# A seventeenth column for epsilon, more copies of keys and values, and another order in the linear-attention phase of a fused fp32 block

**Profiler page.** One profiled execution on the slowest core, in us unless ns is written; L12 is line 12 of the kernel. 1 busy time (PEld: TensorE's weight loads), 2 busy tenths in 40 slices (PEclk: granted clock), 3 DMA queues, 4 the chain that ended last, 5 costly groups with the idle time before them and its releaser, 6 DMA issues.

```text
span 3283.7 us, 84999 instructions
## 1 busy us (share of the span) xinstructions
PE 3166.6 (96%) x25436; PEld 2431.2 (74%) x25436; DVE 2714.0 (83%) x8373; ACT 2151.3 (66%) x5372; POOL 2563.2 (78%) x2892
## 2 busy tenths in 40 slices
PE   5999999789999999999999999999999999999998
PEld 3666666457777777777777777777777777777777
DVE  5999999677878777777777788888888888888885
ACT  3555555447767676767676766776767676767674
POOL 3888888677777777777777777888888888888884
PEclk8999999999999999999999999999999999999999
DMA  6211111100000000000000001111111111111111
GB/s 217 74 44 44 45 45 44 42 11 26 26 25 24 24 24 24 24 24 24 24 24 24 25 25 33 37 37 38 37 38 37 38 38 38 39 38 39 38 37 30
DMA packets 153074, 125.03 MB, mean 38 GB/s; under 512 B 22580, under 2 KB 149032, under 8 KB 152368
## 3 DMA queue, kind: packets, MB, share of 16 engines
q1 hardware_dynamic: 146352, 110.67, 11.1%
q10 hardware_dynamic: 6272, 8.93, 0.9%
HBM read 77.51 MB, written 42.02 MB: 36 GB/s over the span
## 4 chain that ended last, share of the span: by engine, by line
PE 78%; DVE 10%; issue 7%; POOL 2%; ACT 1%; DVEq 1%; DMA 0%; SPq 0%; ACTq 0%; POOLq 0%
PE bank L539 27%; PE bank L735 19%; PE bank L743 10%; PE bank L546 7%; PE bank L708 7%; PE bank L687 6%; DVE shared L1061 2%; DVE a_den L1050 1%; DVE z L1016 1%; DVE a_den L1048 1%; DVE a_moments L1005 1%; DVE a_moments L1081 1%; DVE shared L1042 1%; DVE gated L1076 1%; DVEq L363 0%
## 5 line engine op out<-in xcount | busy, mean ns | idle before, releaser
L735 PEld LDWEIGHTS bank<-zT,W 128*128 128x128 f32 x5632 | 667.1, 192 | 137.3 <-issue 134.9
L539 PE MATMUL bank<-WQKV,xT 128*128 128x512 f32 x1536 | 744.5, 607 | 5.6 <-DVE rotary_work L1115 4.4
L1302 POOL TENSOR_TENSOR rnorm<-clamped,HALF 128x8 f32<-128x8 f32 x256 | 420.4, 1642 | 413.0 <-DVE clamped L1132 406.5
L735 PE MATMUL bank<-zT,W 128*128 128x128 f32 x5632 | 671.0, 275 | 13.8 <-issue 11.8
L1315 POOL TENSOR_TENSOR shared<-shared,share_of 128x512 f32<-128x512 f32 x512 | 584.8, 1170 | 62.1 <-DVE shared L1167 62.1
L904 ACT ACTIVATE shared<-shared,negmax 128x256 f32<-128x256 f32 x1024 | 505.6, 495 | 26.4 <-DVE negmax L1151 24.6
L539 PEld LDWEIGHTS bank<-WQKV,xT 128*128 128x128 f32 x1536 | 263.6, 191 | 217.4 <-issue 214.5
L1129 DVE TENSOR_REDUCE sums<-rotary_work 128x8 f32<-128x512 f32 x256 | 175.6, 686 | 288.7 <-ACT rotary_work L874 284.4
L1167 DVE COPY_PREDICATED shared<-BEYOND,shared 128x256 f32<-128x256 int32 x512 | 404.3, 801 | 0.0
L1151 DVE CUSTOM_DVE_ANT_0 shared<-bank,MASK 128x256 f32<-128x256 f32 x1024 | 365.7, 420 | 0.3 <-issue 0.3
L1325 POOL TENSOR_TENSOR shared<-shared,IDENT 128x256 f32<-128x256 f32 x512 | 362.1, 728 | 0.0
(11 more groups left out here) (144 smaller groups left out, 6669.3 us busy)
## 6 DMA issues: line engine op xcount, KB each, us to landing
X<-xl_rows SPq DMA_DIRECT2D x128, 128.0 KB, 2.3
X<-in_x SPq DMA_DIRECT2D x64, 128.0 KB, 2.1
x_tiles<-ax SPq DMA_DIRECT2D x64, 128.0 KB, 1.7
xl_rows<-axl SPq DMA_DIRECT2D x64, 128.0 KB, 1.7
XS<-xl_rows SPq DMA_DIRECT2D x128, 64.0 KB, 2.4
xm_rows<-X SPq DMA_DIRECT2D x128, 64.0 KB, 1.6
xs<-xm_rows SPq DMA_DIRECT2D x128, 64.0 KB, 1.8
xl_rows<-X SPq DMA_DIRECT2D x64, 128.0 KB, 1.7
```

Source lines behind the costliest of these rows:

```text
L539: mm = nc.tensor.matmul(held(tile, key)[:, 0:cols], lhsT[c], rhs[c], start=(c == 0), stop=(c == len(lhsT) - 1))
L735: mm = nc.tensor.matmul(held(tile, key)[:, k * P:(k + 1) * P], W1[:, tile.l, c, at:at + P], zT[:, c], start=(c == 0), stop=(c == KC - 1))
L1302: G.tensor_tensor(rnorm[q][:], clamped[q][:], HALF[:].to_broadcast((P, LH)), ALU.pow).then_inc(done[f"root_{key}"], 1)
```

**Old kernel.**

| | us |
|---|---|
| three timed runs | 3281.27, 3281.30, 3283.43 (median 3281.3) |
| the profiled execution | 3285.55 |
| its span, first to last instruction | 3283.7 |
| first and last a_mod of a tile (L1284) start at | 73.91 and 636.15 |
| phase L's first load is issued at | 637.27 |

**Task.**

```
h = layernorm(x) * (1 + ca) + sa                    # per sequence
q, k = elu(h @ Wq.T + bq) + 1, elu(h @ Wk.T + bk) + 1
v = h @ Wv.T + bv                                   # 16 heads of 16 columns
step t:  kv += k_t outer v_t;  ksum += k_t
         num = q_t . kv;  den = q_t . ksum + 1e-6   # per head
         out_t = num / den
x = x + ga * (out @ Wo.T + bo)
h = layernorm(x) * (1 + cb) + sb                    # goes to the two layers that follow
```

**Change tried.**

1. `prod` becomes 16 heads by 17 columns. Column 16 is set to epsilon once, at the start; `a_prod` writes columns 0 to 15; L1048 then sums 17 columns, and the separate addition (L1050) goes. `a_den` is no signal any more.
2. `kphiT` gets a second copy and `vpad` two more; they and `prod` lie in `rotary_work`. The waits look correspondingly further back.
3. Three more fills at the start, on DVE, behind the first products on PE (which read `rotary_work` as weights) and ahead of the modulation rows.
4. `ORDER_A` and `BANK_A` are replaced. The pipeline is one slot deeper: 6 instead of 5.
5. The loads of phase L's weights, issued by ACT, are spread over seven tiles instead of eight.

```
-    "SP": [(0, "a_modulation"), (0, "a_load"), (4, "a_keep_x1"), (5, "a_store")],
+    "SP": [(0, "a_modulation"), (0, "a_load"), (5, "a_keep_x1"), (6, "a_store")],
...
-        kphiT, oaT = carve(4096, KC, P), carve(4352, KC, P)
+        kphiT = [carve(4096, KC, P), rotary_work[:, 512:768].rearrange("p (c t) -> p c t", c=KC)]
+        oaT = carve(4352, KC, P)
...
-        prod, qn = carve(5120, AH, AD), carve(5376, AH, AD)
-        vpad = [carve(5632, AH // 2, 2, 2 * AD), carve(3072, AH // 2, 2, 2 * AD)]
+        prod, qn = rotary_work[:, 0:AH * AV].rearrange("p (h d) -> p h d", d=AV), carve(5376, AH, AD)
+        vpad = [carve(5632, AH // 2, 2, 2 * AD), carve(3072, AH // 2, 2, 2 * AD),
+                *(rotary_work[:, at:at + 512].rearrange("p (g e d) -> p g e d", e=2, d=2 * AD) for at in (1024, 1536))]
...
-                if tile.least == tile.most and tile.least < U:
+                if tile.least == tile.most and tile.least < U - 1:
...
-                after(act, filled["sc3"], tile, back=1)
-                copy(flat(kphiT), held(tile, "kphi")[:, 0:D]).then_inc(done["a_keep_kphi"], 1)
+                after(act, filled["sc3"], tile, back=2)
+                copy(flat(kphiT[tile.s % 2]), held(tile, "kphi")[:, 0:D]).then_inc(done["a_keep_kphi"], 1)
...
             dve.wait_ge(modrow_full, 3)
+            V.memset(prod[:, :, AD], EPS_DEN).then_inc(gate_step, 1)
+            for k in (2, 3):
+                V.memset(vpad[k], 0.0).then_inc(gate_step, 1)
...
-                after(dve, filled["num"], tile, back=2)
-                after(dve, filled["kv"], tile, back=2)
+                after(dve, filled["num"], tile, back=4)
+                after(dve, filled["kv"], tile, back=4)
...
-                V.tensor_tensor(prod, held(tile, "cum")[:, 0:D].rearrange("p (h d) -> p h d", h=AH),
+                V.tensor_tensor(prod[:, :, 0:AD], held(tile, "cum")[:, 0:D].rearrange("p (h d) -> p h d", h=AH),
...
-                after(dve, done["a_den"], tile, back=1)
+                after(dve, done["a_rden"], tile, back=1)
                 V.tensor_reduce(a_den[:], prod, AX.X, ALU.add).then_inc(done["a_sums"], 1)
                 after(dve, done["a_sums"], tile)
-                V.tensor_scalar(a_den[:], a_den[:], EPS_DEN, None, ALU.add).then_inc(done["a_den"], 1)
-                after(dve, done["a_den"], tile)
                 V.reciprocal(a_rden[:], a_den[:]).then_inc(done["a_rden"], 1)
```

More of the change, by code:

```diff
@@ L52 @@
 ORDER_A = {
-    "SP": [(0, "a_modulation"), (0, "a_load"), (4, "a_keep_x1"), (5, "a_store")],
[L54 to L61, removed]
+    "SP": [(0, "a_modulation"), (0, "a_load"), (5, "a_keep_x1"), (6, "a_store")],
+    "PE": [(2, "a_project_v"), (3, "a_sum"), (4, "a_number"), (1, "a_turn_z"), (2, "a_cum"), (3, "a_score"), (1, "a_project"),
+           (4, "a_out"), (2, "a_turn_q")],
+    "ACT": [(2, "a_exp"), (3, "a_keep_q"), (4, "a_keep_o"), (1, "a_affine"), (2, "a_keep_kphi"), (2, "a_keep_cum"),
+           (3, "a_copy0"), (3, "a_copy1")],
+    "DVE": [(5, "a_gate"), (6, "a_norm2"), (2, "a_phi"), (5, "a_stats2"), (2, "a_value"), (0, "a_stats"), (3, "a_state"),
+           (2, "a_prod"), (0, "a_norm"), (2, "a_queries"), (3, "a_mask2"), (1, "a_bias"), (3, "a_mask3")],
+    "POOL": [(5, "a_x1"), (6, "a_mod"), (5, "a_root2"), (0, "a_root"), (4, "a_add_state"), (0, "a_pre"), (3, "a_mask0"),
+           (3, "a_mask1")],
 }
@@ L81 @@
 BANK_A = {
-    "av": "20410305", "aqk": "63752641", "aq": "41031020", "num": "26475375", "kv": "63752641", "sc0": "04103752",
-    "sc1": "75264263", "sc2": "16375374", "sc3": "20410105", "awo": "10314204", "az": "16375265", "kphi": "75264763",
-    "cum": "16375224",
+    "av": "27475705", "kv": "01010161", "num": "52642746", "az": "33333333", "kphi": "52642540", "cum": "74757652",
+    "sc0": "10101616", "sc1": "52642740", "sc2": "74757052", "sc3": "65264274", "aqk": "33333333", "awo": "10151610",
+    "aq": "52642640",
 }
@@ L343, in values @@
         def values(tile):
-            return vpad[tile.s % 2].rearrange("p g e (f d) -> p g (e f) d", d=AD)[:, :, 0:4:3]
+            return vpad[tile.s % 4].rearrange("p g e (f d) -> p g (e f) d", d=AD)[:, :, 0:4:3]
         def ages(tile):
@@ L601, in a_score @@
                         rows = slice(g * ROWS, (g + 1) * ROWS)
-                        mm = nc.tensor.matmul(held(tile, f"sc{g}")[:, c * 2 * P:(c + 1) * 2 * P], kphiT[rows, c],
+                        mm = nc.tensor.matmul(held(tile, f"sc{g}")[:, c * 2 * P:(c + 1) * 2 * P], kphiT[tile.s % 2][rows, c],
                                               spreadq[rows, c].rearrange("p e t -> p (e t)"), start=True, stop=True)
@@ L620, in a_number @@
                             mm = nc.tensor.matmul(acc[g * ROWS:(g + 1) * ROWS, c * P:(c + 1) * P],
-                                                  vpad[tile.s % 2][:, c * GROUPS + g, e], sm[:, g, c, e],
+                                                  vpad[tile.s % 4][:, c * GROUPS + g, e], sm[:, g, c, e],
                                                   start=(tile.opens and c == 0 and e == 0), stop=(c == KC - 1 and e == 1),
@@ L799, in load_layers @@
             def load_layers(tile):
-                if tile.least == tile.most and tile.least < U:
+                if tile.least == tile.most and tile.least < U - 1:
                     with nc.allow_non_contiguous_dma(reason="one bias to a partition"):
-                        for dst, src in loads[tile.least::U]:
+                        for dst, src in loads[tile.least::U - 1]:
                             nc.scalar.dma_start(dst, src).then_inc(layers_loaded, 16)
@@ L974, in _ @@
                 else:
-                    before = 3 * (k // 3)
+                    before = 3 * (k // 3) + 3
                     if k == 5:
@@ L996, in _ @@
             V.tensor_tensor(BEYOND[:], CAUSAL[:], IDENT[:], ALU.subtract).then_inc(gate_step, 1)
-            dve.wait_ge(gate_step, 11)
+            dve.wait_ge(gate_step, 14)
             dve.wait_ge(consts_ready, NCONST)
```

2 lines of the change are left out of this document (1 added, 1 removed).

**Predicted.** DVE was taken as the limit, with PE next at 8.36 us a tile; -37.7 for 59 tiles, -2 end, +5 start and +1.1 fills give -33.6, from 3281.3 to 3247.7 us, 8-in-10 range 3237 to 3268.

**Outcome.** Run time went down by 1.1%.

The changed kernel takes 3245.09 us (median of 4 runs, 3243.41 to 3248.47), the kernel before beside it 3282.36 (4 runs, 3281.27 to 3284.47): a ratio of 0.9885, 95% interval 0.9872 to 0.9897. That is 37.3 us less; 33.6 less was forecast. The time lies 2.6 us under the forecast of 3247.7, inside its range. The profiled execution of after took 3245.92, with a span of 3244.1.

The account below looks back on a forecast made before the run.

Parts of the forecast that it names:

- last four tiles: End of phase A, a chain of single tiles: only its first two at the old pace, 2 us less, bounds 0 and 4.
- PE becomes the limit at 8.36: Phase A's tiles: without L1050 PE sets the pace at 8.36 us, a gain of 0.68 a tile; chance 0.70.
- The branches back: At four branches back DVE waits 1.58 for instructions; its slack takes some 0.6, so 4 x 1.0 = 4 us lost.
- The scalings: POOL scales a rotary table piece behind each of eight tiles: 9.15 us beside one, 8 x 0.8 = 6.4 lost.
- The opening tiles: Tiles needing 1 us less of PE, where POOL and DVE do not follow that far: 8 x -0.25 = -2 us.
- The start: Before the first `a_mod`: one more slot costs 5 us, bounds 0 and 8.4, and the three fills 1.1.
- What of L1050's standing still comes back: On DVE: how much of the 0.55 us L1050 stood still returns at another instruction; left open, bounds 0 and 0.55.
- The order at -0.1 to +0.3 a tile: The new order of steps by itself: taken as 0 us a tile, between -0.1 and +0.3.
- The first rival: DVE and POOL with shared ports set the pace, 8.65 us a tile, 3264 us in all; chance 0.20.
- upper end of 8.93: Shared-ports case where instructions exclude each other for their whole length: 8.93 us a tile, 3288 in all; chance 0.03.
- The ring over three engines: PE, ACT and POOL's or DVE's steps from `a_cum` round to the next: 7.3 us, deciding from 8.36 on; chance 0.05.
- No gain: The wait moves elsewhere in the chain, a tile still takes 9.04 us, only the start is paid: 3287; chance 0.05.

Follow-up runs that it names:

- e11_changed_again: The changed kernel run once more, nothing altered, beside the kernel before: 3248.16 us, ratio 0.9891.
- e2_order_only: The changed kernel with L1050 put back and the sum over 16 columns, beside the kernel before: 3309.44 us, ratio 1.0079.
- e6_pe_less: The changed kernel without PE's matrix instructions for the state's share, beside the kernel before: 3242.7 us, ratio 0.9874.
- e4_scaling_first: The changed kernel with all eight rotary table scalings ahead of POOL's first tile, beside the kernel before: 3244.11 us, ratio 0.9872.

**Why the prediction was right.**

The mechanism held: L1050 was on the path, and PE is the next limit. That the sum is as near as 3.7 us is partly luck, since several terms were off in opposite directions. By its own steps, on the profiled executions:

| term | forecast, us | measured, us |
|---|---|---|
| first to 60th `a_mod`, 59 tiles | -37.7 | 503.98 - 539.29 = -35.3 |
| last four tiles | -2 | 19.29 - 22.95 = -3.7 |
| start, with the fills | +6.1 | 76.48 - 73.91 = +2.6 |
| behind the last `a_mod` | 0 | -3.2 |
| sum | -33.6 | -39.6 |

- **DVE is the limit, and L1050 is on its path**: shown. Taking it away alone gives a ratio of 0.9901, the whole change 0.9885; doubling it adds 48 us.
- **PE becomes the limit at 8.36**: 8.29 in the changed kernel, 8.33 in the old order. The sum of PE's groups was 8.35, and came from a slot of opening tiles in which PE hardly waited. That PE is the limit is shown from two sides: 0.33 more on DVE costs 0.08 a tile, 0.55 less on PE gives only what lies between PE's pace and that of POOL with DVE.
- **The branches back, mis-sized**: 1.0 each forecast. The four bodies of eight tiles with a branch take 67.89 to 68.26 us, 1.57 to 1.94 more than 8 x 8.29. The wait itself grew: DVE's four waits are 9.4 us together, where the same view of before had 6.7, with the 1.58 of the earlier trace rows among them. That it stays the same in another place of the order was assumed in silence.
- **The scalings**: forecast 9.15 beside one, measured 9.11 to 9.24. The term was right.
- **The opening tiles**: forecast -2. By difference they and the other tiles at POOL's pace outside the bodies come to -1.8 (59 x 8.29 = 489.1, with 7.0 for the branches, 5.4 for six scalings and 4.3 for the steps to tiles 1 and 2 makes 505.8, against 503.98).
- **The start, mis-sized in both directions**: the extra slot costs less than 5, but in the step to tile 2 there is a loss of 2.6 (1.3 in e11_changed_again) that I had not seen. I put the weight loads of phase L at 0 because ACT has time to issue them, and did not ask what their traffic does to the load of X, nor what stands ahead of that load on SP.
- **What of L1050's standing still comes back**: bounds 0 and 0.55 were given. The account of the instructions left is: `a_norm` 0.79 against 0.44, 0.35 more; `a_phi` 1.02, of which 0.33 is over 0.69; `a_norm2` and the quotient free. Together some 0.7, against 1.56 before. I had expected `a_norm` to run in POOL's idle time. It does not, and the sum hid this, because DVE had 1.1 us to spare.
- **The order at -0.1 to +0.3 a tile**: true only with L1050 gone. With L1050 in place it costs 0.2 and more (e2_order_only), and the term could not show that, for it was costed apart from the edit that goes with it.

The first rival, ports that set the pace at 8.65, does not set it in the changed kernel, where its pace is 8.1 (e6_pe_less), but it is what the order alone and the added product on DVE show, with steps of 9.24. Its upper end of 8.93 was wrong as a sum: it added up the whole lengths of both engines' instructions. What stood still needs less than its length afterwards: `a_norm` (0.40 alone) ends 0.16 behind the instruction that it waited for, and `a_phi` (0.69 alone), which waits in the changed kernel for an `a_x1` that ends at 400.88 + 0.83 = 401.71, ends at 401.23 + 1.03 = 402.26, so 0.55 later. The Trainium skill (SBUF — State Buffer, section "SBUF: two separate sides") says that the one that starts first has the ports for the whole instruction. On who waits for whom the stops shown above agree with it (0.05 behind the masks is 1.50, 0.09 ahead is 0.42); as a sum over a period it gave 8.93, and 8.29 was measured.

The ring over three engines did not show: PE has no waits for ACT ahead of the scores. The margin of 1.7 us that the forecast gave it reaches to 9.05; to 8.36, from where the ring would cost something, its 7.3 leaves 1.1. "No gain" is excluded.

**What to carry to other kernels.**

A tiny instruction that lasts many times what it does elsewhere, and ends with the instruction of another engine, is worth its whole length if its engine is the one waited for; fold it into a neighbour that reads its operand anyway. Before such an edit, ask what pace comes next: here PE's 8.29 and the 8.1 of POOL with DVE stand so close behind the old 9.04 that nothing further on one of them pays. When an order is written by measured durations, look at the start of each pair that can exclude each other: a margin of 0.1 us decided over 1.1 us a tile, and the order was worth nothing without the edit that gave it that margin. When a queue that works in order gets a later store, look at the loads behind it and at what else is being moved when they go out.

**What the runs showed of the hardware that I had not expected.**

- The additions of 16 columns stand still behind POOL (0.47 to 0.73 instead of 0.18), also twice in a row (0.73 and 0.65), whereas the reciprocal of 16 columns (0.25, 0.10 behind the start of POOL's L1282 in the kernel before) and a `TENSOR_SCALAR` of one column (0.15, in the middle of a scaling) do not.
- A quotient that starts 0.05 us behind a pair of POOL's masks takes 1.50 us. It does not wait for both, which take 2.68: it ends 0.21 behind their middle.
- An idle time of PE of 4.04 us (e4_scaling_first) was followed by PE's granted clock at 0.50, the lower of its two levels (1.2 GHz), from 94 to 100 us, while PE was busy again: L548 took 0.69 where it takes 0.38. In e6_pe_less it was 0.62 and 0.53 from 232 to 240 us after an idle time of 1.77.
- A load of 128 KB took 11.4 us to land while the DMA engines were busy all the time (share 1.00 from 78 to 90 us); the load before it, at 68.66, took 5.0.
- The wait of DVE at a loop's branch back is no constant: 1.58 to 1.88 at the four branches of the kernel before, 2.17 to 2.57 in the changed one.
